# The experts' scatter-add skips the spare slots

## The edit

The add's upper bound for a target becomes the last real row, and a target past it is no error but is skipped. The clearing of the spare rows and the size of `out` stay as they are, and so does every wait.

```diff
                 pool.indirect_dma_start(
                     out=out, out_offset=bass.IndirectOffsetOnAxis(ap=target[:, k:k + 1], axis=0),
-                    in_=outs[:, k, :], in_offset=None, bounds_check=N + CAP - 1, oob_is_err=True,
+                    in_=outs[:, k, :], in_offset=None, bounds_check=N - 1, oob_is_err=False,
                     compute_op=ALU.add).then_inc(rows_added[k], 16)
```

## The program it belongs to

```python
def _L0_ffn_ref(x, w_gate, w_shared_up, w_shared_down, w_up, w_down):
    TOPK = 6
    CAP = 512
    ...
    shared = jax.nn.silu(g_s) * y_s @ w_shared_down
    scores = jax.nn.sigmoid(x_flat @ w_gate)
    _, topk_idx = jax.lax.top_k(scores, TOPK)
    ...
    x_disp = jnp.zeros((E, CAP, C), x.dtype).at[flat_e, pos].set(x_flat[token_ids], mode='drop')
    up = jnp.einsum('ecd,edh->ech', x_disp, w_up)
    g_r, v_r = jnp.split(up, 2, axis=-1)
    h_r = jax.nn.silu(g_r) * v_r
    out_r = jnp.einsum('ech,ehd->ecd', h_r, w_down)
    y_ts = out_r[flat_e, pos_c]
    y_ts = jnp.where(valid[:, None], y_ts, 0.0)
    routed = (y_ts.reshape(N, TOPK, C) * w[:, :, None]).sum(axis=1)
    return (shared + routed).reshape(B, T, C)
x = x + jnp.tanh(g_xattn[0]) * _L0_xattn_ref(_layernorm(x, axis=-1), ctx_2048, ...)
x = x + jnp.tanh(g_ffn[0]) * _L0_ffn_ref(_layernorm(x, axis=-1), ...)
```

## The kernel as it stood

| what | value |
|---|---|
| time, median of three runs (lowest to highest) | 3126.56 us (3124.34 to 3127.48) |
| time of the profiled execution | 3126.63 us |
| span of the profiled execution | 3124.9 us |
| TensorE (PE) busy | 2985.4 us, 96% of the span |
| VectorE (DVE), ScalarE (ACT), GpSimd (POOL) busy | 2189.9, 1350.7, 1420.4 us |
| the adds on GpSimd (L1948), 256 of them | 402.9 us busy, 1574 ns each |
| the gathers on GpSimd (L1914), 256 of them | 356.2 us busy, 1391 ns each |

### Profiler output for the unedited kernel

The page is one execution under the profiler, slowest core; times in us unless marked ns, Lnnn a source line. Parts: engine busy times, 40 slices in busy tenths (PEclk is TensorE's granted clock), DMA queues, the critical chain, the costliest instruction groups (busy, mean ns, idle before and its releaser), DMA issues.

```text
span 3124.9 us, 62718 instructions
## 1 busy us (share of the span) xinstructions
PE 2985.4 (96%) x21264; PEld 1810.9 (58%) x21264; DVE 2189.9 (70%) x3794; ACT 1350.7 (43%) x2189; POOL 1420.4 (45%) x1334
## 2 busy tenths in 40 slices
PE   6999999999999996999999999999999999999996
PEld 5677777777777763444444445555555555555552
DVE  5777777777777774777777766666666666666663
ACT  5444444444444443111111125555555555555552
POOL 3222222222222215355555654666666666666663
PEclk8999999999999998999999999999999999999998
DMA  6333333433333335444444558999999999999996
GB/s 216 91 90 85 85 89 106 102 86 83 90 85 91 82 95 186 122 135 135 136 138 137 142 169 210 273 280 273 270 279 279 266 276 274 275 284 271 285 274 137
DMA packets 429404, 545.46 MB, mean 175 GB/s; under 512 B 226247, under 2 KB 324551, under 8 KB 429232
## 3 DMA queue, kind: packets, MB, share of 16 engines
q1 hardware_dynamic: 349360, 308.07, 33.0%
q0 software_dynamic: 79872, 235.06, 32.0%
HBM read 340.27 MB, written 203.88 MB: 174 GB/s over the span
## 4 chain that ended last, share of the span: by engine, by line
PE 80%; DVE 9%; issue 4%; DMA 3%; POOL 2%; ACT 1%; SPq 0%; DVEq 0%; POOLq 0%; ACTq 0%
PE eturn_ps L2152 7%; PE proj_ps L867 4%; PE proj_ps L869 4%; PE proj_ps L868 4%; PE proj_ps L913 3%; PE g_ps L2163 3%; PE v_ps L2163 3%; PE v_ps L2162 3%; PE g_ps L2162 3%; PE v_ps L2161 3%; PE g_ps L2161 3%; PE edown_ps L2180 3%; PE edown_ps L2178 3%; PE edown_ps L2179 3%; PE proj_ps L914 3%
## 5 line engine op out<-in xcount | busy, mean ns | idle before, releaser
L1948 POOL DMA_INDIRECT out<-outs,target x256 | 402.9, 1574 | 305.0 <-ACT outs L2039 245.0
L2062 DVE TENSOR_TENSOR ext_lo<-eturn_ps,ext_hi 128x1024 f16<-128x1024 f32 x254 | 311.0, 1225 | 257.3 <-ACT ext_hi L1999 254.3
L1914 POOL DMA_INDIRECT rows<-rows_dram,index x256 | 356.2, 1391 | 118.6 <-POOL index L1910 59.9
L1999 ACT ACTIVATE ext_hi<-eturn_ps 128x1024 f16<-128x1024 f32 x254 | 259.9, 1023 | 215.3 <-PE eturn_ps L2152 215.3
L867 PE MATMUL proj_ps<-ct_hi,wk_wv_hi 128*128 128x256 f16 x1024 | 282.5, 276 | 21.3 <-DVE wk_wv_lo L720 9.6
L867 PE MATMUL proj_ps<-xt,wq_wo_hi 128*128 128x256 f16 x1024 | 279.4, 273 | 3.6 <-DVE whole L696 1.8
L868 PE MATMUL proj_ps<-ct_lo,wk_wv_hi 128*128 128x256 f16 x1024 | 282.3, 276 | 0.0
L869 PE MATMUL proj_ps<-ct_hi,wk_wv_lo 128*128 128x256 f16 x1024 | 282.2, 276 | 0.0
L869 PE MATMUL proj_ps<-xt,wq_wo_lo 128*128 128x256 f16 x1024 | 279.1, 273 | 0.0
L868 PE MATMUL proj_ps<-xt,wq_wo_hi 128*128 128x256 f16 x1024 | 279.1, 273 | 0.0
L2039 ACT ACTIVATE outs<-edown_ps,weight 128x512 f32<-128x512 f32 x256 | 176.0, 687 | 235.4 <-PE edown_ps L2180 222.8
(11 more groups left out here) (207 smaller groups left out, 7327.8 us busy)
## 6 DMA issues: line engine op xcount, KB each, us to landing
ew_in<-w_up SPq DMA_DIRECT2D x64, 1024.0 KB, 7.7
ew_in<-w_down SPq DMA_DIRECT2D x64, 512.0 KB, 8.3
x_in<-x SPq DMA_DIRECT2D x16, 1024.0 KB, 6.1
v_dram<-vt SPq DMA_DIRECT2D x64, 256.0 KB, 2.1
late<-v_dram SPq DMA_DIRECT2D x32, 512.0 KB, 7.6
attn_dram<-attn SPq DMA_DIRECT2D x64, 256.0 KB, 2.1
a_in<-attn_dram SPq DMA_DIRECT2D x32, 512.0 KB, 4.1
rx_in<-x SPq DMA_DIRECT2D x32, 512.0 KB, 4.3
```

The costliest lines, as they stand in the source:

```text
L1914: pool.indirect_dma_start(out=rows[par][:, k, :], out_offset=None, in_=rows_dram, in_offset=bass.IndirectOffsetOnAxis(ap=index[:, par, k:k ...
L1948: pool.indirect_dma_start(out=out, out_offset=bass.IndirectOffsetOnAxis(ap=target[:, k:k + 1], axis=0), in_=outs[:, k, :], in_offset=None, ...
L1999: act.activation(xt_hi[e.base % 2][:, :, k * P:(k + 1) * P], turned_ps(e, k), ACT.Copy).then_inc(xt_hi_made, 1)
L2062: dve.tensor_tensor(xt_lo[e.base % 2][:, :, cols], turned_ps(e, k), xt_hi[e.base % 2][:, :, cols], ALU.subtract).then_inc(xt_lo_made, 1)
```

## A guess before measuring

The prediction took TensorE to bound the expert loop and DMA to end the wait only in the tail. Savings of 1.2 + 2.7 + 2.7 = 6.6 us took 3126.6 to 3120.0 us, range 3115.5 to 3125.5 us.

## Measured

The edit hardly moved the run time (-0.27%).

The changed kernel takes 3117.56 us (median of 11 runs, 3113.97 to 3125.74) against 3126.56 us before (11 runs). The ratio is 0.9973 with a 95% interval of 0.9965 to 0.9982, which is 8.4 us less (0.0027 x 3126.56). The profiled execution's span is 3115.7 us instead of 3124.9.

A forecast was written before the change was run, and what follows sets the result against it.

The forecast's parts named there:

- TensorE gets nothing while the experts run: Expert loop: TensorE, busy 400.00 of 400.00 us, sets the pace, so adds moving fewer bytes were counted as saving nothing.
- A quarter of the rows is spare: All experts' adds: a quarter of the 32,768 added rows are spare, on average 128 of an expert's 512.
- In the tail the landing of the adds ends the wait: Last three experts: DMA ends the wait only there, so fewer added rows save 6.6 us in all.
- the first term: Expert 61's adds, awaited by the target cast for expert 62: only about 1.2 us, then the add awaits its output tile.
- The second term: Expert 62's adds, which the target cast for expert 63 waits for: 2.7 us saved.
- The price of a row: Last expert's adds: an add of 0.52 MB (128 rows) takes 2.7 us at 195 GB/s.
- The way to the other side: GpSimd in the tail: deciding skips lengthens adds from 1.54 to 2.5 us, costing 8 us, about 3128 us; slower 0.06.
- the last term: Expert 63's own adds, which the kernel's end stands behind: 2.7 us saved, one add less.

## Review

### Why the prediction was right, and where its sizes were off

**The main cause.** The gain comes from the last three experts, whose adds land sooner because they move fewer rows: the wait for expert 62's adds became 2.4 us shorter and the drain of expert 63's 4.0 us (experts are numbered from 0 to 63). When spare slots were skipped in these three alone the kernel took 0.9977 of the time before (7.2 us less) for 2.31 MB not moved; when they were skipped in the other 61 alone, it took 0.9995 with an interval across 1, for 31.3 MB not moved. The measured change of all is 0.9973, 8.4 us.

**TensorE gets nothing while the experts run: right as far as it can be measured.** The prediction counted nothing there, because TensorE was busy 400.00 of 400.00 us although the DMA engines were full. A run that left out all adds of the first 61 experts, at a DMA share of 0.53, took 0.9993 (0.9984 to 1.0002). What the prediction overlooked is small: the engine wasn't quite untouched. In the profiled execution before, ScalarE waited 2.58 us for an expert's up weights, and that expert took 2.0 us longer than its like. Another stall cost 0.8 us. Such waits vary between executions; a kernel that merely allowed the skip and added every row lost 0.7 us to them instead of 2.8. Neither skipping the spare rows in the first 61 experts alone nor leaving out all their rows shows that ending these waits is worth more than the interval.

**A quarter of the rows is spare: right.** 8,215 slots were skipped, which is 25% of 32,768. The bytes of the software queue that the adds did not account for, read as gathered rows, gave this before any run.

**In the tail the landing of the adds ends the wait: right, with two of the three sizes off.** The prediction had 1.2 + 2.7 + 2.7 = 6.6 us for experts 61, 62 and 63; the trace shows 0.9 + 2.4 + 4.0 = 7.3 us. All are read from one profiled execution of each kernel. That the sum came out so close is partly luck: the first term was too large and the last too small.

The first term was misread, though its bound by the output tile was right. The prediction took the 1.2 us between GpSimd's target cast for expert 62 and the first add as a wait for that add's output tile. The same 1.24 us lie between cast and first add at expert 63 (3101.97 to 3103.21 us), whose first tile had been written by 3094 us, so they are not that wait. In the changed kernel the cast came 2.5 us earlier against the last gating product (VectorE's product of the gate and its sigmoid for the last expert), but the first add only 0.4 us: now it did wait for its tile. The other 0.5 us is the first add itself, 1.56 instead of 2.04 us on GpSimd. Both gains, 0.9 us in all, also stand in the profiled execution of a kernel that merely allowed the skip and added every row, so this term isn't shown to have brought anything.

The spare slots of the three experts differ: in the windows of their adds 261, 192 and 304 packets are under 512 B in the changed kernel, and 64 in each in the kernel before, so they have 197, 128 and 240. The second term fits: expert 62 has just the average, and the wait for its adds fell by 2.4 us. The mis-sized term is the last. It took an average expert, with 128 spare slots, for the one that ends the kernel, which has 240. The software queue in the last expert's adds, before and then after (windows 3103.2 to 3118.5 us and 3098 to 3110 us):

```profile
DMA packets 576, 2.10 MB, mean 137 GB/s; under 512 B 64, under 2 KB 64, under 8 KB 576
...
q0 software_dynamic: 576, 2.10, 77.5%
```

```profile
DMA packets 576, 1.12 MB, mean 93 GB/s; under 512 B 304, under 2 KB 304, under 8 KB 576
...
q0 software_dynamic: 576, 1.12, 55.9%
```

304 - 64 = 240 packets became short ones, and 512 - 240 = 272 rows are 1.11 MB. The DMA engines' work fell from 0.775 x 15.3 = 11.9 us to 0.559 x 12.0 = 6.7 us, that is by 5.2 us. The end came only 4.0 us earlier after the last issue, and the four issues lie 1.84 us apart either way. The likely reason is that with so few rows the DMA engines no longer lag far behind the issue of the last add. Before, that add left GpSimd at 3110.3 us and the DMA engines were full from 3110 to 3115 us (share 1.06); after, it left at 3105.1 us, and from 3105 to 3110 us the share was 0.30. The price of a row was about right: 2.7 us per 128 rows of DMA work, against 5.2 x 128 / 240 = 2.8 us.

**The way to the other side did not come about.** Deciding which slots to skip could have lengthened each add on GpSimd. The 256 adds took 402.9 us before and 402.6 us after, and a kernel that merely allowed the skip, with no target past the bound, took 0.9998 of the time before.

**What stays open.** The 7.3 us of the tail and the 8.4 us of the ratio differ by less than the interval; whether the loop adds about 1 us isn't settled. That the pace of the issues kept the last term from gaining the full 5.2 us is argued from the trace; no run changed that pace. How far the tail would fall with still fewer rows wasn't tried.

### What to carry to other kernels

Bytes taken off full DMA engines were worth, in this kernel, what the work that sets the pace had to wait for them: 31 MB in the loop were worth too little to measure, and 2.3 MB in the tail 7 us. Price such a change by the stretch in which a transfer ends the last wait, here the drain behind the last matmul. Where the work depends on data, count it for the very pieces that end the kernel (240 spare slots), not by the average (128). And before the time between two instructions is counted as a wait that can be saved, look whether it also stands where there was nothing left to wait for, as the 1.24 us between cast and first add did.

### What the runs showed of the hardware

- A skipped slot of an indirect add is still a packet: 429,404 packets before and after. It costs little: scaling the last expert's 11.9 us of DMA work by 272 of 512 rows gives 6.3 us, and 6.7 us were measured, so by this estimate 240 skipped slots took about 0.4 us. With nearly every row of the first 61 experts skipped, an add landed 2.7 us after its issue (median of all), against 7.9 us in the kernel before.
- Skipping costs and saves GpSimd nothing: the last add of expert 62 and that of expert 63 take 1.54 us before and after, so the issue of four adds, 1.84 us apart, stays whatever is skipped.
- Adding into DRAM ran at 2.10 MB in 11.9 us of DMA work, about 177 GB/s. The Trainium skill (DMA: Bandwidth & Descriptors, section "Anatomy of one DMA — SWDGE (gpsimd) path") gives about 2.0 us plus the bytes at 436 GB/s for a DMA issued from GpSimd; by that, 2.10 MB would be 4.8 us of data movement, an estimate. For these adds the trace doesn't agree, and the trace decides.
